# Numbering expert tiles from 3e, and spreading the weight splits of a fused attention and mixture-of-experts kernel over 17 tiles

**Trace summary.** The page is one execution under the profiler, slowest core; times in us unless marked ns, Lnnn a source line. Parts: engine busy times, 40 slices in busy tenths (PEclk is TensorE's granted clock), DMA queues, the critical chain, the costliest instruction groups (busy, mean ns, idle before and its releaser), DMA issues.

```text
span 344.6 us, 8785 instructions
## 1 busy us (share of the span) xinstructions
PE 284.6 (83%) x3152; PEld 246.0 (71%) x3153; DVE 209.7 (61%) x547; ACT 147.8 (43%) x247; POOL 169.4 (49%) x159
## 2 busy tenths in 40 slices
PE   7798999903688689988999999979898989989730
PEld 2576886702287589778889999969797878968620
DVE  2889998989779769536464655535644554544500
ACT  1466897768255645422425343424332425314200
POOL 4534424203543535476656565646557474573430
PEclk9999995965899989999999999999999999998985
DMA  7985647393399987668777778657767685875226
GB/s 234 390 176 166 185 183 232 145 350 143 107 337 316 389 276 216 186 167 257 204 256 200 252 212 283 175 182 253 207 204 212 213 237 159 259 204 155 33 32 243
DMA packets 32471, 74.37 MB, mean 216 GB/s; under 512 B 4535, under 2 KB 18525, under 8 KB 32061
## 3 DMA queue, kind: packets, MB, share of 16 engines
q10 hardware_dynamic: 11693, 42.27, 32.2%
q1 hardware_dynamic: 12176, 21.76, 19.3%
q0 software_dynamic: 8576, 9.99, 17.1%
HBM read 27.06 MB, written 11.29 MB: 111 GB/s over the span
## 4 chain that ended last, share of the span: by engine, by line
PE 63%; DVE 14%; DMA 8%; issue 6%; POOL 3%; ACT 2%; SPq 1%; DVEq 0%; POOLq 0%; ACTq 0%
PE ps L1006 9%; PE ps L1008 9%; PE ps L1007 9%; PE ps L1023 8%; PE ps L1024 8%; PE ps L1025 8%; DMA arena<-u_rows,src 4%; DVE w_lo L602 3%; PE ps L988 2%; DMA z_rows<-arena,dst 2%; PE ps L901 2%; DVE arena L752 2%; DMA xs<-in_x 2%; PE ps L922 2%; DVE stats L609 1%
## 5 line engine op out<-in xcount | busy, mean ns | idle before, releaser
L1006 PE MATMUL ps<-arena,xs 128*128 128x128 f16 x576 | 100.3, 221 | 8.6 <-issue 8.5
L556 ACT ACTIVATE ps<-ps 128x512 f32<-128x512 f32 x74 | 42.7, 582 | 140.6 <-PE ps L1008 117.5
L1008 PE MATMUL ps<-arena,xs 128*128 128x128 f16 x576 | 100.5, 221 | 1.1 <-issue 1.1
L1007 PE MATMUL ps<-arena,xs 128*128 128x128 f16 x576 | 100.5, 220 | 0.9 <-issue 0.8
L392 POOL DMA_INDIRECT z_rows<-arena,dst x37 | 60.3, 1629 | 83.0 <-DVE arena L806 65.6
L813 DVE SCALAR_TENSOR_TENSOR arena<-ps,arena 128x512 f16<-128x512 f32 x74 | 47.7, 686 | 79.4 <-ACT arena L562 64.7
L1023 PE MATMUL ps<-w_hi,arena 128*128 x296 | 81.7, 276 | 4.6 <-issue 4.6
L1024 PE MATMUL ps<-w_lo,arena 128*128 x296 | 81.6, 276 | 0.8 <-issue 0.8
L1025 PE MATMUL ps<-w_hi,arena 128*128 x296 | 81.4, 275 | 0.6 <-issue 0.5
L1006 PEld LDWEIGHTS ps<-arena,xs 128*128 128x128 f16 x576 | 56.8, 99 | 11.1 <-issue 10.9
L1007 PEld LDWEIGHTS ps<-arena,xs 128*128 128x128 f16 x576 | 56.8, 99 | 2.7 <-issue 2.3
(11 more groups left out here) (174 smaller groups left out, 329.9 us busy)
## 6 DMA issues: line engine op xcount, KB each, us to landing
xs<-w_hi ACTq DMA_DIRECT2D x36, 512.0 KB
xs<-w_lo ACTq DMA_DIRECT2D x36, 512.0 KB
stage<-in_L_ffn_W SPq DMA_DIRECT2D x16, 1024.0 KB, 7.7
xs<-in_x SPq DMA_DIRECT2D x4, 512.0 KB, 6.9
u_rows<-arena ACTq DMA_DIRECT2D x4, 512.0 KB, 5.5
z_rows<-xs ACTq DMA_DIRECT2D x1, 2048.0 KB, 6.5
out<-z_rows SPq DMA_DIRECT2D x2, 1024.0 KB, 6.6
arena<-u_rows,src POOLq DMA_INDIRECT x39
```

The lines of the kernel that those rows point to most:

```text
L556: act.activation(ps[:, 2 + half], ps[:, half], ACT.Silu, scale=1.0 / (W_SCALE * X_SCALE)).then_inc(silu_done, 1)
L1006: pe.matmul(o, hi[:, part], xh[:, s, k], start=(k == 0), stop=False)
L1007: pe.matmul(o, hi[:, part], xl[:, s, k], start=False, stop=False)
L1008: ins = pe.matmul(o, lo[:, part], xh[:, s, k], start=False, stop=(k == KD - 1))
```

**Starting point.**

| what | value |
|---|---|
| time, median of 3 runs | 346.01 us (343.69 to 355.1) |
| profiled execution, its own time / span | 346.38 us / 344.6 us |
| busy: TensorE (PE), VectorE (DVE), ScalarE (ACT), GpSimd (POOL) | 83%, 61%, 43%, 49% of the span |
| chain that ended last: PE, DVE, DMA, issue | 63%, 14%, 8%, 6% |
| DMA queue q1 (loads from SyncE, among them the 16 chunks) | 21.76 MB, 19.3% of 16 engines' span |
| DMA queue q10 (issued by ScalarE, among them the copies of W1) | 42.27 MB, 32.2% |
| mean granted TensorE clock | 0.935 of full speed |

**Task.**

```python
x = x + tanh(g_xattn[0]) * xattn(layernorm(x), ctx, ctx, Wq, bq, Wk, bk, Wv, bv)
x = x + tanh(g_ffn[0]) * ffn(layernorm(x), gamma, beta, router_w, W1, W2)

def ffn(x, gamma, beta, router_w, W1, W2):        # E = 8, K = 2, D = 256, H = 1024
    xn = layernorm(x) * gamma + beta
    probs = softmax(xn @ router_w.T / 1.5)
    w, idx = top_k(probs, 2)
    wdense = sum(one_hot(idx, 8) * w[..., None], axis=-2)
    h = silu(einsum('btd,edf->betf', xn, W1))
    y = einsum('betf,efd->betd', h, W2)
    return einsum('bte,betd->btd', wdense, y) + x
```

**Change tried.** Each expert's first tile is numbered 3e or later: the running sum of tile counts becomes a running maximum with 3e and a sum, and the expert of a tile is bounded by its number divided by three. The table of tiles grows from 39 to 50 entries. Four chunks are split before the tiles and three more have only their upper halves made there; the lower halves of the other twelve go to steps 0 to 16, at most one a step. The first 17 steps are written out instead of the first 7; the loop of six then turns three times and two more steps are written out. Waits of the tiles for lower halves follow the new numbering. The working arrays of the routing are moved within their buffer.

```diff
+GAP = 3
+
-TILES = (TOP * B * S + E * (P - 1)) // P
+TILES = max(GAP * k + min((TOP * B * S + (E - k) * (P - 1)) // P, (E - k) * B * S // P) for k in range(E))
...
-FILL = [[1], [2], [3], [4, 5], [6, 7]]
-ROUTING_UPPER = [8, 9, 10]
-LATE_UPPER = [[], [], [11], [12], [13], [14], [15]]
-LATE_LOWER = [[8, 9], [10], [11], [12], [13], [14], [15]]
+FILL = [[1], [2], [], [], [3]]
+ROUTING_UPPER = [4, 5, 6]
+LATE_LOWER = [[4], [5], [], [6], [7], [], [8], [9], [], [10], [11], [], [12], [13], [], [14], [15]]
+LATE_UPPER = [[n for n in ns if n not in ROUTING_UPPER] for ns in LATE_LOWER]
...
-            turns = (SURE - PEELED) // BODY - 1
+            turns = (SURE - PEELED) // BODY
...
             for j in range(SURE):
-                if j + 4 < TILES:
-                    pool.wait_ge(uT_ready, j + 2)
-                    gather(j + 4)
+                pool.wait_ge(uT_ready, j + 2)
+                gather(j + 4)
                 add_rows(j)
-                if j + 3 < TILES:
-                    weigh(j + 3)
+                weigh(j + 3)
...
-                    act.wait_ge(w_lo_made, 2 * min(j, E - 1) + 1)
+                    act.wait_ge(w_lo_made, 2 * min(j // GAP, E - 1) + 1)
...
-            link(dve.tensor_scalar(ecnt[:, 1], ecnt_i[:, 1], 1.0, None, ALU.max))
-            link(dve.tensor_tensor_scan(ecnt[:, 2], ones_f[:, 0:E], ecnt[:, 1], 0.0, ALU.mult, ALU.add))
+            link(dve.tensor_scalar(ecnt[:, 1], ecnt_i[:, 1], 0.0, None, ALU.max))
+            link(dve.tensor_tensor_scan(ecnt[:, 2], first_no[:], ecnt[:, 1], 0.0, ALU.max, ALU.add))
...
-            dve.tensor_scalar(etab[:, 0:TILES], etab_f, float(E - 1), float(2 * CHUNK), ALU.min, ALU.mult).then_inc(etab_made, 1)
+            link(dve.scalar_tensor_tensor(out=etab_f, in0=etab_f, scalar=float(E - 1), in1=latest_no[0:1, 0:TILES],
+                                          op0=ALU.min, op1=ALU.min))
+            dve.tensor_scalar(etab[:, 0:TILES], etab_f, float(2 * CHUNK), None, ALU.mult).then_inc(etab_made, 1)
...
-                    pe.wait_ge(w_lo_made, 2 * min(j, E - 1) + 2)
+                    pe.wait_ge(w_lo_made, 2 * min(j // GAP, E - 1) + 2)
```

More of the change, by code:

```diff
@@ L106, in gated_attention_moe @@
         at_tile = view(0, PAIRS * TILES // 2, BF16).rearrange("p (k t a) -> p k t a", k=TOP, t=NT)
[L107 to L119, removed]
+        coded = view(800, PAIRS * 2 * TILES // 2, BF16).rearrange("p (k t c a) -> p k t c a", k=TOP, t=NT, c=2)
+        at_lane = view(2400, PAIRS * P // 2, BF16).rearrange("p (n b) -> p n b", n=PAIRS)
+        tot = view(4448, E * NT).rearrange("p (e t) -> p e t", e=E)
+        cum = view(4576, E * NT).rearrange("p (e t) -> p e t", e=E)
+        pos = view(4704, NT * E).rearrange("p (t e) -> p t e", e=E)
+        picked = view(4832, PAIRS * E).rearrange("p (k t e) -> p k t e", k=TOP, t=NT)
+        ecmp = view(5088, TILES * E)[0:1].rearrange("p (a e) -> p a e", a=TILES)
+        slot = view(5488, 3 * PAIRS).rearrange("p (n c) -> p n c", n=3)
+        slot_i = view(5584, 3 * PAIRS, I32).rearrange("p (n c) -> p n c", n=3)
+        code = view(5680, 2 * TILES).rearrange("p (n c) -> p n c", n=2)
+        dstf = view(5780, 2 * TILES).rearrange("p (n c) -> p n c", n=2)
+        etab_f = view(5880, TILES)[0:1]
+        slot_i2 = view(5930, TILES, I32)
+        tile_no = view(6800, TILES)
+        unused_row = view(6850, TILES)
+        latest_no = view(6900, -(-TILES // GAP) * GAP)
+        pair, src, dst = view(6960, TILES, I32), view(7010, TILES, I32), view(7060, TILES, I32)
         ug = view(0, 3 * D).rearrange("p (s d) -> p s d", s=3)
@@ L135, in gated_attention_moe @@
         lane_no = sb("lane_no", [P, P], BF16)
-        tile_no = sb("tile_no", [P, TILES])
         choice_lane = sb("choice_lane", [P, TOP])
@@ L139, in gated_attention_moe @@
         ttile_no = sb("ttile_no", [P, NT])
-        unused_row = sb("unused_row", [P, TILES])
+        first_no = sb("first_no", [P, E])
         expo = sb("expo", [P, G])
@@ L171, in gated_attention_moe @@
         ecnt_i = sb("ecnt_i", [P, 2, E], I32)
-        pair = sb("pair", [P, TILES], I32)
-        src = sb("src", [P, TILES], I32)
-        dst = sb("dst", [P, TILES], I32)
         slot_w = sb("slot_w", [P, 3])
@@ L216, in gated_attention_moe @@
         N_ROWS, N_VECTORS = 6, 3
-        N_CONST = 9
+        N_CONST = 11
         x_view = x.rearrange("b (p i) d -> b p i d", p=P)
@@ L342, in _ @@
             numbers(lane_no[:], [[1, P]], 0, 0)
-            numbers(tile_no[:], [[1, TILES]], 0, 0)
+            numbers(tile_no, [[1, TILES]], 0, 0)
+            numbers(latest_no, [[1, -(-TILES // GAP)], [0, GAP]], 0, 0)
+            numbers(first_no[:], [[GAP, E]], 0, 0)
             numbers(choice_lane[:], [[P, TOP]], 1, 1)
@@ L346, in _ @@
             numbers(expert_no[:], [[0, G], [1, E]], 0, 0)
-            numbers(unused_row[:], [[0, TILES]], UNUSED + NT, 1)
+            numbers(unused_row, [[0, TILES]], UNUSED + NT, 1)
             for t in range(NG):
@@ L395, in _ @@
             for j in range(SURE):
-                if j + 4 < TILES:
-                    pool.wait_ge(uT_ready, j + 2)
-                    gather(j + 4)
+                pool.wait_ge(uT_ready, j + 2)
+                gather(j + 4)
                 add_rows(j)
-                if j + 3 < TILES:
-                    weigh(j + 3)
+                weigh(j + 3)
             pool.wait_ge(etab_made, 1)
             with pool.If(tiles_used(mybir.EngineType.Pool) > SURE):
-                pool.wait_ge(uT_ready, TILES - 2)
-                gather(TILES)
                 for j in range(SURE, TILES):
+                    if j + 4 <= TILES:
+                        pool.wait_ge(uT_ready, j + 2)
+                        gather(j + 4)
                     add_rows(j)
+                    if j + 3 < TILES:
+                        weigh(j + 3)
                 pool.wait_ge(scattered[(TILES - 1) % 3], 16 * ((TILES - 1) // 3 + 1))
@@ L410, in _ @@
                 pool.wait_ge(scattered[(SURE - 1) % 3], 16 * ((SURE - 1) // 3 + 1))
-                for j in range(SURE, TILES):
+                for j in range(SURE, SURE + 4):
                     pool.wait_ge(gathered[j % 3], 16 * (j // 3 + 1))
+                for j in range(SURE, SURE + 3):
                     pool.wait_ge(weighed[j % 3], 16 * (j // 3 + 1))
@@ L507, in _ @@
                         norm_x(3)
-                    else:
-                        upper(FILL[t + 1][0])
+                    for n in FILL[t + 1][:1] if t >= 2 else ():
+                        upper(n)
                     turned_u(t - 1)
@@ L563, in step @@
                                    scale=H_SCALE).then_inc(hh_made, 1)
-                if not isinstance(j, int) or 0 < j < SURE - 2:
+                if not isinstance(j, int) or 0 < j < SURE - 2 or SURE <= j < TILES - 2:
                     fetch(j + 2, phase % 2)
@@ L581, in more @@
             def more():
-                for j in range(SURE, TILES):
+                for j in (SURE, SURE + 1):
                     fetch(j, j % 2)
@@ L747, in _ @@
             for k in range(TOP):
-                ins = dve.tensor_tensor(at_tile[:, k], tile_no[:].unsqueeze(1).to_broadcast([P, NT, TILES]),
+                ins = dve.tensor_tensor(at_tile[:, k], tile_no.unsqueeze(1).to_broadcast([P, NT, TILES]),
                                         tile_of[:, k].unsqueeze(2).to_broadcast([P, NT, TILES]), ALU.is_equal)
@@ L757, in _ @@
             link(dve.tensor_copy(code.rearrange("p c a -> p (c a)"), ps[:, 7, 256:256 + 2 * TILES]))
-            dve.scalar_tensor_tensor(out=dstf[:, 0], in0=code[:, 0], scalar=0.0, in1=unused_row[:], op0=ALU.is_equal, op1=ALU.mult)
+            dve.scalar_tensor_tensor(out=dstf[:, 0], in0=code[:, 0], scalar=0.0, in1=unused_row, op0=ALU.is_equal, op1=ALU.mult)
             link(dve.scalar_tensor_tensor(out=dstf[:, 1], in0=code[:, 0], scalar=float(NT), in1=code[:, 1],
                                           op0=ALU.mult, op1=ALU.add))
-            link(dve.scalar_tensor_tensor(out=pair[:], in0=dstf[:, 1], scalar=float(-NT), in1=dstf[:, 0],
+            link(dve.scalar_tensor_tensor(out=pair, in0=dstf[:, 1], scalar=float(-NT), in1=dstf[:, 0],
                                           op0=ALU.add, op1=ALU.add))
-            dve.tensor_scalar(src[:], pair[:], B * S - 1, None, ALU.bitwise_and).then_inc(index_made, 1)
-            link(dve.tensor_scalar(slot_i2, pair[:], 12, 11, ALU.arith_shift_right, ALU.arith_shift_left))
+            dve.tensor_scalar(src, pair, B * S - 1, None, ALU.bitwise_and).then_inc(index_made, 1)
+            link(dve.tensor_scalar(slot_i2, pair, 12, 11, ALU.arith_shift_right, ALU.arith_shift_left))
             dve.wait_ge(index_made, 1)
-            dve.tensor_tensor(dst[:], src[:], slot_i2, ALU.add).then_inc(dst_made, 1)
+            dve.tensor_tensor(dst, src, slot_i2, ALU.add).then_inc(dst_made, 1)
             dve.tensor_tensor(ecmp, tile_no[0:1].unsqueeze(2).to_broadcast([1, TILES, E]),
@@ L1040, in step @@
```

(4 more changed lines are left out.)

**Forecast.** It took two stretches to matter: the end of attention and routing, where VectorE holds the chain of waits, and the first expert tiles. Sum: 346.0 - 16 (tiles) - 4.2 (attention) + 1.2 (routing) = 327 us, range 316 to 341 us.

**Effect.** Slower: a run takes 4.6% more time than it did.

The kernel became slower: 364.43 us (median of 10 runs, 358.77 to 367.49) beside 346.51 us (median of 10 runs of the kernel before). The ratio is 1.046, with a 95% interval of 1.040 to 1.052. This ratio compares only the runs within 1.5% of the fastest of their kernel; the medians of all runs give 1.052. The prediction was 327 us, and its range of 316 to 341 us did not hold the time.

The account below looks back on a forecast made before the run.

Parts of the forecast that it names:

- the count of steps: Expert tiles: seven steps from 93.42 to 160.93 us (67.5 us), then 29 steps of 5.48 us each to 319.82 us.
- 29 us of excess in seven steps: First expert tiles: the seven steps with the eight late lower splits cost 29.1 us more than seven undisturbed ones.
- a gain of 16 us: First expert tiles: of the 29.1 us excess 13 us stay, so the change saves 16 us.
- 27 us of load traffic: Tile stage: nine chunk loads at about 3.1 us of all DMA engines each, against 27 us free in 17 steps.
- 13 us of delay: First 17 tile steps: the part of the excess left for start-up and some late gathers, as DMA is full.
- 4.2 us: Attention: one split less on the chain saves 2.2 us, emptier ScalarE and VectorE queues another 2 us.
- The routing grew about as said: Routing: comparing with 50 tile numbers instead of 39 adds 0.4 us to the 1.53 us pair, about 0.8 us elsewhere.
- VectorE has room for one split a step: Tile steps: VectorE is busy 2.8 us of 5.48 us, so one split of about 2.2 us just fits.
- no more than 37 tiles: Tile numbering: the 327 us holds if the new numbering still needs at most 37 tiles.
- the rival that the prediction named: Tile stage: delay goes with each chunk, not crowding; 14.6 us more, 358 us; chance of a slower kernel 0.09.
- 3.6 us a chunk: Tile stage: delay per late chunk, from 29.1 us over eight chunks; twelve chunks would make 43.7 us.

**Why the prediction was wrong.**

**The main cause of the slowdown.** Only four chunks instead of eight were split before the tiles, so nine weight loads of 1 MB instead of five fell among the tile steps. There they fill the DMA engines (335 to 350 GB/s at a share of about 1.00), and the gathers that every step needs come late: TensorE waited 18.4 us for them, before the change 4.5 us. It stops, and works the next step at a lower clock. Shown: with these nine loads cut to 64 KB, and every split left in place, the first 17 steps took 98.0 us instead of 127.3 us, and the kernel 336.8 us beside 339.7 us of the kernel before; the wait for gathers fell to 1.0 us. By the medians, with five loads in the tile stage the new kernel took 1.008 times the time before (crowded) and 1.021 times (spread over the steps); with nine, 1.055 (crowded) and 1.052 (spread, the change itself).

**The step that failed first: the count of steps.** In the prediction's terms the first 17 steps took 122 us before (67.5 us for seven, 5.48 us for each of ten) and were to take 106 us. Measured are 108.5 and 127.3 us: it had 14 us too many before and 21 us too few after, and these two make up nearly all of the 37 us by which it missed. The prediction took the transposes at 160.93 us of the kernel before for the opening of step 7 (rows of the chain further on lie 5.5 us apart, which fits its 5.48 us a step), and so found 29 us of excess in seven steps. The count of matmuls on one line of the product with W1 (L1006), 16 in each step, gives another number (kernel before; length, busy us of PE and PEld with counts, clock, DMA share, GB/s):

```profile
93.40:160.90 67.50, 28.82 (x160) 16.10 (x161) 0.97 0.82 267
160.90:319.80 158.90, 71.57 (x416) 40.68 (x417) 0.99 0.71 215
```

160 / 16 is ten steps, not seven, at 6.75 us each; and 416 / 16 is 26 later steps at 6.11 us, not 29 at 5.48 us. Beside its own later rate the early stretch was only 6.4 us too long, and beside 5.5 us a step 12.5 us. So more than half of the 29 us, out of which a gain of 16 us was to come, did not exist. In all, the eight late chunks cost little where they were: the first 17 steps took 108.5 us with five loads, against 98.0 us with the nine loads cut away, about 2 us a load.

**The second: a mean taken for room.** The prediction set 27 us of load traffic against 27 us of free DMA time over 17 steps, called that full, and left 13 us of delay. But loads do not use the gaps that gathers and copies leave. Two of them start one after the other when two lower splits end, and the DMA engines are then full for 9 to 11.5 us, in which one step is done instead of two. The nine loads cost 127.3 - 98.0 = 29.3 us, about 3 us each, not 13 us in all; with the loads whole and the splits cut short the 17 steps took 118.4 us, so some 9 us of this need both. The Trainium skill, "DMA: Bandwidth & Descriptors", section "Queues, rings and completion order", states that each DMA engine takes turns between the queues that have work for it, a packet at a time; a small gather would then share the engines with a load instead of going ahead of it. That fits the late gathers, but no run here shows packets taking turns.

**The third: the price of a stop.** It was left out that TensorE pays twice. In the 11.5 us stretch that ends at 131.5 us it is busy for 5.96 us; the step behind it runs at a granted clock of 0.71 and takes 7.5 us instead of 5.5 us, with TensorE busy throughout. After the stops that end at 154.0 and 180.0 us the clock is 0.68 and 0.76. A full clock is the 2.4 GHz level and half of it the 1.2 GHz level, so these steps mix both. In the 17 steps TensorE was busy about 8 us longer than before for the same work. This is a part of the loss and not its condition: with the nine loads crowded the mean clock of these steps was 0.96, and they still took 121.7 us, of which TensorE stood idle 21.4 us.

**The fourth: nothing came from attention.** 4.2 us were to be saved there, 2.2 us by one split less on the chain and 2 us by emptier queues of ScalarE and VectorE. Step 0 began at 94.9 us instead of 93.4 us. The pair of splits that had 4.40 us on the chain is gone from it, and work of ScalarE, TensorE and GpSimd stands in its place. The routing grew about as said: the two comparisons with the tile numbers went from 1.53 to 1.89 us on the chain, and the 32 with lane numbers, which should have stayed, from 7.21 to 7.81 us.

**What was right.** VectorE has room for one split a step: with the loads cut and all splits left, TensorE was idle for only 2.6 us in 17 steps. The numbering still needs no more than 37 tiles (37 scatters in both profiles). And the rival that the prediction named, within the 9% that it gave to a slower kernel, was near the truth in kind: the delay goes with each chunk and not with their crowding, 358 us. That it was near in size as well is luck: its 3.6 us a chunk came from the wrong count, for twelve chunks; by loads the runs show about 2 us with five and about 3 us with nine.

**What the splits add.** With the twelve late splits cut to a sixteenth and the loads left whole, the kernel took 1.028 times the time before, against 1.052 with whole splits, so about 2.4 of the 5.2 points go with the splits, on top of loads and not without them. Part of it is seen on GpSimd, which writes the descriptors of gathers and scatters (kernel after; start us, length us, engine, what):

```profile
116.28 2.28 DVE L609 SCALAR_TENSOR_TENSOR w_lo<-stage,w_hi 128x2048 f16<-128x2048 f32 x1
...
121.53 2.28 DVE L609 SCALAR_TENSOR_TENSOR w_lo<-stage,w_hi 128x2048 f16<-128x2048 f32 x1
```

```profile
117.01 3.04 POOL L397 DMA_INDIRECT z_rows<-arena  x1 [3.15 <-DMA z_rows<-arena]
...
121.65 2.99 POOL L367 DMA_INDIRECT arena<-u_rows,arena  x1 [0.30 <-issue]
130.03 1.62 POOL L397 DMA_INDIRECT z_rows<-arena  x1 [5.39 <-DMA z_rows<-arena]
```

A scatter whose descriptors are written beside a split takes 3.04 us instead of 1.62 us, and a gather 2.99 us instead of 0.96 us; with the splits cut short none in the first 17 steps took over 1.7 us. How much of the loss these 1.4 to 2.0 us each make was not tried. The Trainium skill, "SBUF — State Buffer", section "SBUF: two separate sides" (the box on the SWDGE trap), says that while VectorE runs an operation in one of its two-port modes, GpSimd is locked out and cannot write descriptors. The delay here looks like that, but no run shows that the split runs in such a mode.

**What stays open.** The numbering and the longer table with the old schedule took 342.55 us beside 339.68 us, an interval of 0.982 to 1.055: a cost of a few us can be neither shown nor excluded. That the scatters' wait for one another is the main way of the delay, as the chain suggests, did not hold: with two targets, and each scatter waiting for the one two before, the time was 1.045 times that before, against 1.052; a smaller part is not excluded. Whether the spacing of the loads costs anything is open too: the medians differ by 1.3 points with five loads and by 0.3 the other way with nine. Late gathers were what TensorE waited for; that late copies of W1 would have stopped it next was not tried.

**What to carry to other kernels.**

Before moving a preparation step into a later stage, ask which transfers move along with it: here a split that fitted VectorE's gaps brought a 1 MB load that did not fit between the small transfers each step waits for. Count the iterations of a stretch by an instruction that occurs a known number of times in each, never by the spacing of rows in the chain, which leaves rows out. And a mean DMA share with room says nothing of bursts: look at the windows of a few us in which loads start.

**What had not been expected of the hardware.**

- Removing work ahead of the tiles did not bring them forward. Step 0 began at 93.4 us in the kernel before; in the five kernels that had fewer splits in attention, whose code up to there does nearly the same, it began between 93.5 and 100.0 us. In the two latest (nine loads cut to 64 KB, and nine loads crowded) the granted clock between 40 and 50 us was 0.55 and 0.62, in the other three 0.83, in the kernel before 1.00. What lowered the clock was not tried, and since nearly the same work gave 0.55 and 0.83, the number of splits alone does not set it.
- Taking a wait of 34.8 us off GpSimd, with scatters on the chain for 14% of the span, left most of the loss in place (1.045 instead of 1.052): TensorE still waited 9.5 us for gathers. The length of a wait on the chain is not what its removal gives back.
